# Attention stages of a vision tower on one core: who begins the loads of x and of the residual, and where GpSimd's copies for V stand

## The chip, the cores and the metric

The program runs on one core of a Trainium2 chip. The metric is the device time of one execution in microseconds. The engines are TensorE (PE), VectorE (DVE), ScalarE (ACT), GpSimd (POOL) and SyncE (SP). SP computes nothing; it begins transfers (DMAs). ACT and POOL can begin transfers too, each on a queue of its own.

## The reference

64 images of 3 × 128 × 128 are cut into 64 patches each, so there are 4096 tokens of 192 numbers. A first block embeds them and applies a feed-forward, an attention and the feed-forward again; then come a second attention with a layer norm and a routed feed-forward with a layer norm. Attention is over the 64 tokens of an image, with 12 heads of 16. Cut to the two attentions:

```python
    def sparse_attn(y):                       # first attention, y = ff(x)
        qkv = (y @ qkv_w + qkv_b).reshape(B, nW, WIN, 3, NH, dh)
        q, k, v = (qkv[:, :, :, 0], qkv[:, :, :, 1], qkv[:, :, :, 2])
        scores = jnp.einsum('bwqhd,bwkhd->bwhqk', q, k) * dh ** (-0.5)
        a = jax.nn.softmax(scores, axis=-1)
        o = jnp.einsum('bwhqk,bwkhd->bwqhd', a, v).reshape(B, N, D)
        return o @ proj_w + proj_b
    identity = x
    x = ff(x)
    x = sparse_attn(x)
    x = x + identity
    identity = x
    x = ff(x)
    x = x + identity
...
h = _layernorm(h + _L0_attn_ref(h, L0_attn_w_qkv, ...), axis=-1)   # second attention
h = _layernorm(h + _L0_ffn_ref(h, L0_ffn_Wg, ...), axis=-1)
```

## The kernel before, in words

The program is six stages one after the other, with a barrier between them: patches, feed-forward, attention (names at1), feed-forward with preparation of the experts' weights, attention (at2), routing, experts. Only `att_stage` is touched; it is built twice, and the second time `normed` is true (its output is layer-normed token by token and stored as rows of h).

A stage of attention goes over NT = 8 tiles t of 512 tokens; u = t % 2 says which of two buffers a tile uses. A tile has BLK = 4 slots j of 128 tokens (two images each); n = 4t + j counts slots. Tiles 0 and 1 are written out, tiles 2 to 5 are a hardware loop of two turns, and 6 to 8 are written out again. Each engine has its own program, in which the order of its steps is the order of the code; semaphores join the engines.

What a slot does, and on which engine: PE forms the scores of the slot's 128 tokens (L1146 to L1148) from q and kb; DVE takes the maxima (L1050); PE subtracts them (L1155, `less_max`); ACT takes exp into ee (L972) and a 16-bit copy eh (L975); POOL forms the rest el = ee − eh (L875). One slot later PE transposes eh and el (L1192), and ACT and DVE copy the result to et. Two slots later PE multiplies with V (L1212, from vb); three slots later the normalized output is transposed, copied to ot by ACT (L965, L966) and DVE (L1055, L1058), and multiplied with the output weights, to which the residual res is added on PE too. In the second stage this output product stands in every slot, one slot's tokens each (L85 for `at_pp`), and res of tile t is waited for in slot 3 of tile t. In the first stage it stands in slots 2 and 3 for the tile before (L74, L1223).

Ahead of a tile PE projects x to k and q in three parts (L74 for `at_pq`): part 0 of tile t + 2 in slot 3 of tile t, parts 1 and 2 of tile t + 1 in slots 0 and 1. ACT and DVE bring the result to ks in two halves (high and low). From there SP spreads it by small transfers into kb (L758, 16 partitions each) and q (L765): `place_first` is 16 kb for part 0, `place_rest` is 4 q for part 1 and then 8 kb and 2 q for part 2. The scores of a tile wait for all of these. Between `place_first` and `place_rest` stands SP's load of x for tile t + 2 (L810), and behind `place_rest` its load of the residual (L815); each is 768 KB.

V: PE forms it for the first half of the next tile (v = 0) in slot 2 and for the second (v = 1) in slot 0. ACT and DVE and POOL split it into three 16-bit parts in vt (L933, L1029, L937, L852, L941). Two engines then copy vt to vb: ACT does the images' crossed halves (`place_other`, L750), POOL the other two (`place_own`, L856), i = 0 and i = 1, both in slots 0 and 2.

Of the kernel before, what the change touches and what calls it, by code (L numbers as in the profile page):

```python
# [15 lines left out]
F32 = mybir.dt.float32  # L16
# [12 lines left out]
TILE = 512  # L29
# [580 lines left out]
def att_stage(nc, stored, s_kp, name, state_in, state_res, w_att, cols_d, ident_d, state_out=None, rows_d=None, sel_d=None,  # L610
# [11 lines left out]
    with ExitStack() as ctx:  # L622
# [28 lines left out]
        pp = m.ps("pp", [P, TILE])  # L651
        s_wl, s_wh, s_c0, s_c, s_id = (m.sem(n) for n in ("w_lo", "w_hi", "biases_loaded", "consts_loaded", "ident"))
        s_w = m.sems("w_loaded", 4)
        s_x, s_res = m.sems("x_loaded", 2), m.sems("res_loaded", 2)
        s_one, s_pl, s_pre = m.sem("one"), m.sems("kq_placed", 3), m.sem("preloaded")
        s_qk, s_qkh, s_qkl = m.sem("qk"), m.sem("qk_hi"), m.sem("qk_lo")
        s_v, s_va, s_vr, s_vb2, s_vr2, s_vc, s_vpa, s_vpp = (m.sem(n) for n in
# [52 lines left out]
        def value_of(t, j):  # L710

            if j == 1 and not (isinstance(t, int) and not 1 <= t < NT):
                return t, 1
            if j == 3 and not (isinstance(t, int) and t >= NT - 1):
                return t + 1, 0
            return None

        def value_before(t, j):

# [47 lines left out]
        with nc.Block() as block:  # L767

            @block.sync
            def _(sp):  # L770
                w_d = w_att.rearrange("p (a b) -> p a b", a=2)
                sp.dma_start(part(wraw, 0), part(w_d, 0)).then_inc(s_w[0], 16)
                sp.dma_start(x[:, 0].bitcast(F32), state_in[:, :, 0:TILE]).then_inc(s_x[0], 16)
                sp.dma_start(cols[:], cols_d).then_inc(s_c0, 16)
                for k in range(1, WCH):
                    sp.dma_start(part(wraw, k), part(w_d, k)).then_inc(s_w[k], 16)
                sp.dma_start(idraw, ident_d[0]).then_inc(s_c, 16)
                sp.dma_start(idf[:], ident_d[1]).then_inc(s_c, 16)
                if normed:
                    sp.dma_start(rows[:], rows_d).then_inc(s_c, 16)  # L780
                    sp.dma_start(sel[:], sel_d).then_inc(s_c, 16)
                sp.dma_start(x[:, 1].bitcast(F32), state_in[:, :, TILE:2 * TILE]).then_inc(s_x[1], 16)
                for to, src in preload:
                    sp.dma_start(to[:], src).then_inc(s_pre, 16)
                def made(t, j):
                    n = 3 * t + j + 1
                    sp.wait_ge(s_qkl, n if isinstance(t, int) else sp.snap(n))

                def place_first(t, u):

                    read = BLK * (t - 1)
                    need(sp, s_sc, read if isinstance(t, int) else sp.snap(read))
                    made(t, 0)
                    place_k(sp, u, 0, 0, 0, s_pl[0])
                    place_k(sp, u, 0, 1, TOK, s_pl[0])

                def place_rest(t, u):

                    made(t, 1)
                    place_q(sp, u, 1, 0, 0, s_pl[1])  # L800
                    place_q(sp, u, 1, 1, TOK, s_pl[1])
                    if not at_start(t):
                        made(t, 2)
                        place_k(sp, u, 2, 2, 0, s_pl[2])
                        place_q(sp, u, 2, 2, TOK, s_pl[2])

                def load_x(t, u):

                    sp.wait_ge(s_v, 2 * (t - 1))
                    sp.dma_start(x[:, u].bitcast(F32), state_in[:, :, bass.ds(t * TILE, TILE)]).then_inc(s_x[u], 16)  # L810

                def load_res(t, u):

                    need(sp, s_pj, (t - 1) * (4 if normed else 2))
                    sp.dma_start(res[:, u].bitcast(F32), state_res[:, :, bass.ds(t * TILE, TILE)]).then_inc(s_res[u], 16)  # L815

                def body(t, u):
                    if not (isinstance(t, int) and t >= NT - 1):
                        place_first(t + 1, 1 - u)
                    if not (isinstance(t, int) and t >= NT - 2):  # L820
                        load_x(t + 2, u)
                    if not (isinstance(t, int) and t >= NT - 1):
                        place_rest(t + 1, 1 - u)
                    load_res(t, u)

                place_first(0, 0)
                place_rest(0, 0)
                body(0, 0)
                body(1, 1)
                with sp.Fori(0, 2) as i:  # L830
                    body(2 * i + 2, 0)
                    body(2 * i + 3, 1)
                body(6, 0)
                body(7, 1)
                if preload:
                    sp.wait_ge(s_pre, 16 * len(preload))

            @block.gpsimd
            def _(pool):
# [27 lines left out]
                def slot(t, u, j):  # L867
# [8 lines left out]
                    if normed and not (isinstance(n, int) and not 3 <= n < LASTS + 3):  # L876
                        pool.wait_ge(s_ve, n - 2)
                        nc.gpsimd.tensor_tensor(rstd[:], ve[:], half[:], ALU.pow).then_inc(s_rt, 1)
                    if value_of(t, j):
                        second_rest(*value_of(t, j))  # L880
                    if value_before(t, j):
                        tv, v = value_before(t, j)
                        for i in range(2):
                            if i == 1 and normed and not (isinstance(n, int) and n < 4):
                                pool.wait_ge(s_rt, n - 2)
                            place_own(n, tv, u, v, i)
                    if with_norm:
                        pool.wait_ge(s_oh, n - 3)
                        pool.dma_start(hidden[bass.ds((n - 4) * P, P), :], out[:, j % 2]).then_inc(s_st[j % 2], 16)
# [21 lines left out]
            def _(act):  # L911
# [37 lines left out]
                def slot(t, u, j):  # L949
# [33 lines left out]
                        value_third(*value_before(t, j))  # L983
                    if value_before(t, j):
                        place_other(*value_before(t, j), u)
                    if j == 2 and not (isinstance(t, int) and t >= NT - 1):
                        value_first(t + 1, 0)
                    if j == 0 and not (isinstance(t, int) and not 1 <= t < NT):
# [125 lines left out]
            def _(pe):  # L1114

                def project(t, u, j):
                    xs = (x[:, u, 0], x[:, u, 1], x[:, u, 2])
                    if j == 0:
                        need(pe, s_x[u], 8 * (t - u) + 16)

                    first = isinstance(t, int) and t == 0
                    need(pe, s_qkl, j - 1 if first else 3 * t + j)
                    to = projected(t, j)[:].rearrange("p (i s n) -> p i s n", i=2, n=TOK)
                    product_fm(nc, to, WK, slice(P * j, P * j + P), tuple(by_image(k) for k in xs)).then_inc(s_qk, 1)

                def values(t, u, v):
                    need(pe, s_vr, 2 * t + v)
# [41 lines left out]
                def slot(t, u, j):  # L1169
# [45 lines left out]
                    if not normed and j >= 2 and not at_start(t):  # L1215
# [1 line left out]
                        pe.wait_ge(s_otl, 2 * BLK * t)  # L1217
                        need(pe, s_ol, 2 * (t - 1) + a)
                        if a == 0:
                            need(pe, s_res[uu], 8 * (t - 1 - uu) + 16)  # L1220
                        product_fm(nc, pp[:], WO, slice(P * a, P * a + P), (ot[:, uu, 0], ot[:, uu, 1], ot[:, uu, 2]), last=False)
                        if a == 0:
                            nc.tensor.matmul(pp[:], idr[:, 0], res[:, uu, 0], start=False, stop=False)  # L1223
# [4 lines left out]
                    if normed:  # L1228
                        if not (isinstance(n, int) and not 3 <= n < LASTS + 3):
# [1 line left out]
                            pe.wait_ge(s_otl, 2 * (n - 2))  # L1231
                            need(pe, s_y, n - 3)
                            if j == 3:
                                need(pe, s_res[uu], 8 * (t - uu) + 16)
                            product_tm(nc, pp[:, 0:D], tuple(ot[:, uu, k, at] for k in range(3)), WO, slice(0, D), last=False)
                            nc.tensor.matmul(pp[:, 0:D], res[:, uu, 0, at], idr[:, 0], start=False, stop=False)
                            nc.tensor.matmul(pp[:, 0:D], res[:, uu, 1, at], idr[:, 0], start=False, stop=False)
# [531 lines left out]
```

## Time and profile before

| | |
|---|---|
| median of 3 runs | 1143.62 us (1142.86 to 1149.32) |
| profiled execution, own time | 1144.89 us |
| its span | 1143.3 us |
| busy: PE, DVE, ACT, POOL | 915.0, 681.5, 548.0, 379.0 us |
| share of the span | 80%, 60%, 48%, 33% |
| mean granted clock of TensorE | 0.905 of full |

The span is the stretch from the first to the last instruction in the profile. Times in rows are microseconds from the span's start. The first attention stage lies between about 258 and 505 us, the second between about 660 and 930 us.

### The profile page before, as it was taken

The page shows a single profiled execution, that of the slowest core. Times are in us where ns is not written, and L with a number is a line of the kernel's source. Part 1 is how long each engine was busy: PE and PEld are TensorE (multiplying, and loading weights), DVE is VectorE, ACT ScalarE, POOL GpSimd, SP SyncE. Part 2 cuts the span into 40 slices and gives each one's busy share as a digit, 9 for nine tenths or more (in the row PEclk, how much of TensorE's full clock was granted, in tenths as well). Part 3 has the DMA queues.
Part 4 walks back from the last instruction along what each step waited for, and adds up shares of the span by engine and source line. Part 5 has one row for each costly group of instructions (what it writes and reads, how often), then busy time and mean ns, then how long its engine had stood idle before and what let it go on. Part 6 is the DMA issues. An engine that isn't in the chain of part 4 may idle for free. (4 is left out here: it accounts for less than half of the span.)

```text
span 1143.3 us, 22352 instructions
## 1 busy us (share of the span) xinstructions
PE 915.0 (80%) x7162; PEld 789.6 (69%) x7162; DVE 681.5 (60%) x1587; ACT 548.0 (48%) x910; POOL 379.0 (33%) x398
## 2 busy tenths in 40 slices
PE   4894799964698999837999836899998844899991
PEld 4884588853587888726888625888888833788890
DVE  3996455531366676624666413676777742688883
ACT  3341333323477887813443225575776503655540
POOL 1342000013244555610212133465666610033333
PEclk9997799996899999977999967898999965999995
DMA  6342576425445556315557353454554004656641
GB/s 257 146 185 110 189 258 235 156 83 148 112 119 142 143 155 176 99 56 153 208 208 252 117 167 84 119 126 122 138 141 129 16 20 162 252 197 225 245 172 30
DMA packets 113611, 172.86 MB, mean 151 GB/s; under 512 B 61952, under 2 KB 71744, under 8 KB 108544
## 3 DMA queue, kind: packets, MB, share of 16 engines
q1 hardware_dynamic: 101888, 138.62, 39.3%
q0 software_dynamic: 11328, 33.11, 8.2%
q8 instruction: 39, 0.64, 0.2%
q14 instruction: 36, 0.29, 0.1%
q10 hardware_dynamic: 320, 0.20, 0.1%
HBM read 94.21 MB, written 40.85 MB: 118 GB/s over the span
## 5 line engine op out<-in xcount | busy, mean ns | idle before, releaser
L875 POOL TENSOR_TENSOR at_el<-at_ee,at_eh 128x768 f16<-128x768 f32 x64 | 105.5, 1649 | 166.8 <-ACT at_vt L941 123.0
L519 ACT ACTIVATE ff_g<-ff_hid,ff_bias 128x512 f32<-128x512 f32 x96 | 65.6, 689 | 146.9 <-PE ff_hid L78 146.9
L557 DVE CAST ff_gh<-ff_g 128x512 fp32r<-128x512 f32 x96 | 52.8, 550 | 95.9 <-ACT ff_g L519 95.4
L1050 DVE TENSOR_REDUCE at_mx<-at_sc 128x12 fp32r<-128x768 f32 x64 | 61.3, 957 | 47.1 <-PE at_sc L1148 45.8
L1146 PE MATMUL at_sc<-kb,q 128*128 128x256 f32 x192 | 62.2, 324 | 30.0 <-DMA q<-at_ks 23.6
L1212 PE MATMUL at_po<-vb,at_et 128*128 128x68 bf16 x1920 | 71.8, 195 | 11.1 <-DVE at_ot L1058 9.1
L1212 PEld LDWEIGHTS at_po<-vb,at_et 128*128 128x128 f16 x1920 | 64.7, 98 | 21.2 <-issue 18.3
L584 PE MATMUL ff_acc<-ff_gh,ff_wh 128*128 128x512 f32 x192 | 76.5, 398 | 0.2 <-DVE ff_gl L559 0.2
L586 PE MATMUL ff_acc<-ff_gl,ff_wh 128*128 128x512 f32 x192 | 76.1, 396 | 0.0
L585 PE MATMUL ff_acc<-ff_gh,ff_wl 128*128 128x512 f32 x192 | 75.6, 394 | 0.0
L856 POOL TENSOR_TENSOR vb<-at_vt,at_one 64x576 bf16<-64x576 bf16 x64 | 73.1, 1141 | 4.9 <-ACT at_vt L941 2.5
L972 ACT ACTIVATE at_ee<-at_sc 128x768 f32<-128x768 f32 x64 | 51.8, 810 | 44.4 <-PE at_sc L1155 44.2
L323 PE MATMUL pe_emb<-pe_wh,pe_xh 128*128 128x192 f32 x192 | 55.9, 291 | 21.4 <-DVE pe_wl L301 14.4
L1621 PE MATMUL mo_acc<-mo_w,mo_gh 128*128 128x384 f32 x240 | 69.5, 362 | 0.2 <-DVE mo_ya L1559 0.2
L559 DVE TENSOR_TENSOR ff_gl<-ff_g,ff_gh 128x512 fp32r<-128x512 f32 x96 | 66.5, 692 | 3.3
L1522 ACT ACTIVATE mo_g<-mo_hid,mo_w 128x512 f32<-128x512 f32 x60 | 41.1, 685 | 55.2 <-PE mo_hid L78 36.6
L74 PE MATMUL ff_hid<-ff_x,ff_wh 128*128 128x512 f32 x96 | 39.4, 411 | 30.8 <-DMA ff_x<-x 30.8
L1146 PEld LDWEIGHTS at_sc<-kb,q 128*128 128x128 f32 x192 | 38.9, 203 | 34.2 <-issue 25.3
L1433 POOL DMA_DIRECT2D out<-mo_out x76 | 40.6, 534 | 59.3 <-issue 47.7
L1622 PE MATMUL mo_acc<-mo_w,mo_gl 128*128 128x192 f32 x240 | 60.2, 251 | 0.0
L965 ACT ACTIVATE at_ot<-at_po,at_cols 128x128 fp32r<-128x128 f32 x64 | 23.5, 367 | 71.0 <-PE at_po L1179 70.6
L1148 PE MATMUL at_sc<-kb,q 128*128 128x256 f32 x192 | 57.1, 297 | 0.0
(271 smaller groups left out, 2917.9 us busy)
## 6 DMA issues: line engine op xcount, KB each, us to landing
mo_w<-expert_first SPq DMA_DIRECT2D x10, 1539.0 KB, 6.2
mo_w<-expert_second SPq DMA_DIRECT2D x10, 1248.0 KB, 8.4
pe_raw<-patches SPq DMA_DIRECT2D x8, 1536.0 KB, 6.6
ff_x<-x SPq DMA_DIRECT2D x16, 768.0 KB, 6.2
at_res<-x SPq DMA_DIRECT2D x16, 768.0 KB, 5.4
kb<-at_ks SPq DMA_DIRECT2D x368, 32.0 KB, 2.0
q<-at_ks SPq DMA_DIRECT2D x92, 128.0 KB, 5.1
x<-pe_out POOLq DMA_DIRECT2D x8, 768.0 KB, 3.9
```

What stands on the lines that cost most here:

```text
L519: nc.scalar.activation(g[:, n % HB], hid[n % HB][:], ACT.Gelu_apprx_tanh, bias=bias[:, f:f + 1]).then_inc(s_g, 1)
L559: nc.vector.tensor_tensor(gl[:, n % RING], g[:, n % HB], gh[:, n % RING].bitcast(F32), ALU.subtract).then_inc(s_gl, 1)
L584: nc.tensor.matmul(o, w2(wh, f, k), h, start=f == 0, stop=False)
L585: nc.tensor.matmul(o, w2(wl, f, k), h, start=False, stop=False)
L586: last = nc.tensor.matmul(o, w2(wh, f, k), l, start=False, stop=end)
L856: return lambda dst, src: nc.gpsimd.tensor_tensor(dst, src, ones, ALU.mult)
L875: nc.gpsimd.tensor_tensor(el[:, j % 2], ee[:, j % 2], eh[:, j % 2], ALU.subtract).then_inc(s_el, 1)
L1050: nc.vector.tensor_reduce(mx[:], s3, AX.X, ALU.max).then_inc(s_mx, 1)
L1146: nc.tensor.matmul(o_, qh, kh, start=g != 1, stop=False, skip_group_check=True)
L1212: last = nc.tensor.matmul(o_, et[:, j % 2, e, P * hp:P * hp + P], vb[:, uu, :, 3 * jj + v, hp], start=k == 0, stop=k == len(terms) - 1)
L1621: nc.tensor.matmul(o, h, both, start=f == 0, stop=False, skip_group_check=True)
L1622: last = nc.tensor.matmul(o[:, 0], l, both[:, 0], start=False, stop=f == NC - 1, skip_group_check=True)
```

## The change

SP no longer begins x of tiles 2 to 7 and the residual of tiles 2 to 7. ACT does, at the end of its slot 1: in tile t it begins x of tile t + 2 (t up to 5) and then the residual of tile t (t from 2). The residuals of tiles 0 and 1 are begun by SP ahead of the loop, behind the kb and q of tile 0. PE waits on new semaphores for what ACT begins. POOL's copies `place_own` are no longer both in slots 0 and 2: i = 0 stands in slots 0 and 2, i = 1 in slots 1 and 3, ahead of that slot's `second_rest`.

```diff
-        s_x, s_res = m.sems("x_loaded", 2), m.sems("res_loaded", 2)
+        s_x, s_res0 = m.sems("x_loaded", 2), m.sems("first_res_loaded", 2)
+        s_xa, s_res = m.sems("x_loaded_by_act", 2), m.sems("res_loaded_by_act", 2)
...
+        def value_kept(t, j):
+
+            return not (isinstance(t, int) and not 1 <= t < NT)
...
-                def load_x(t, u):
-
-                    sp.wait_ge(s_v, 2 * (t - 1))
-                    sp.dma_start(x[:, u].bitcast(F32), state_in[:, :, bass.ds(t * TILE, TILE)]).then_inc(s_x[u], 16)
-
-                def load_res(t, u):
-
-                    need(sp, s_pj, (t - 1) * (4 if normed else 2))
-                    sp.dma_start(res[:, u].bitcast(F32), state_res[:, :, bass.ds(t * TILE, TILE)]).then_inc(s_res[u], 16)
-
                 def body(t, u):
-                    if not (isinstance(t, int) and t >= NT - 1):
-                        place_first(t + 1, 1 - u)
-                    if not (isinstance(t, int) and t >= NT - 2):
-                        load_x(t + 2, u)
-                    if not (isinstance(t, int) and t >= NT - 1):
-                        place_rest(t + 1, 1 - u)
-                    load_res(t, u)
+                    place_first(t + 1, 1 - u)
+                    place_rest(t + 1, 1 - u)
 
                 place_first(0, 0)
                 place_rest(0, 0)
+                for k in range(2):
+                    sp.dma_start(res[:, k].bitcast(F32), state_res[:, :, k * TILE:k * TILE + TILE]).then_inc(s_res0[k], 16)
                 body(0, 0)
                 body(1, 1)
...
+                    if value_kept(t, j):
+                        if j % 2 and normed and not (isinstance(n, int) and n < 4):
+                            pool.wait_ge(s_rt, n - 2)
+                        place_own(n, t, u, j // 2, j % 2)
                     if value_of(t, j):
                         second_rest(*value_of(t, j))
-                    if value_before(t, j):
-                        tv, v = value_before(t, j)
-                        for i in range(2):
-                            if i == 1 and normed and not (isinstance(n, int) and n < 4):
-                                pool.wait_ge(s_rt, n - 2)
-                            place_own(n, tv, u, v, i)
...
                         place_other(*value_before(t, j), u)
+                    if j == 1 and not (isinstance(t, int) and t >= NT - 2):
+                        act.wait_ge(s_v, 2 * (t + 1))
+                        act.dma_start(x[:, u].bitcast(F32), state_in[:, :, bass.ds((t + 2) * TILE, TILE)]).then_inc(s_xa[u], 16)
+                    if j == 1 and not (isinstance(t, int) and not 2 <= t < NT):
+                        act.wait_ge(s_pj, (t - 1) * (4 if normed else 2))
+                        act.dma_start(res[:, u].bitcast(F32), state_res[:, :, bass.ds(t * TILE, TILE)]).then_inc(s_res[u], 16)
...
-                    if j == 0:
-                        need(pe, s_x[u], 8 * (t - u) + 16)
+                    if j == 0 and isinstance(t, int) and t < 2:
+                        pe.wait_ge(s_x[u], 16)
+                    elif j == 0:
+                        pe.wait_ge(s_xa[u], 8 * (t - u))
...
-                            need(pe, s_res[uu], 8 * (t - 1 - uu) + 16)
+                            residual_loaded(t - 1, uu)
```

SP at the start of the first attention stage before, from tile 0's kb on (kb and q are spread from ks, at_x and at_res are the loads of x and of the residual):

```order
L758 DMA kb<-at_ks 16x512 x16
L765 DMA q<-at_ks 64x8x64 x4
L758 DMA kb<-at_ks 16x512 x16
L810 DMA at_x<-y 128x3x512
L765 DMA q<-at_ks 64x8x64 x4
L758 DMA kb<-at_ks 16x512 x8
L765 DMA q<-at_ks 64x8x64 x2
L815 DMA at_res<-x 128x3x512
```

and in the changed kernel:

```order
L763 DMA kb<-at_ks 16x512 x16
L770 DMA q<-at_ks 64x8x64 x4
L819 DMA at_res<-x 128x3x512 x2
L763 DMA kb<-at_ks 16x512 x16
L770 DMA q<-at_ks 64x8x64 x4
L763 DMA kb<-at_ks 16x512 x8
L770 DMA q<-at_ks 64x8x64 x2
```

Two residuals have moved ahead of tile 1's kb, and x no longer stands between them and tile 1's q.

ACT in the loop of the second attention stage, from the exp of slot 1 to that of slot 2, before:

```order
L972 ACTIVATE at_ee<-at_sc 128x768
L975 CAST at_eh<-at_ee 128x768
L979 COPY at_et<-at_pt 128x768
L937 CAST at_vt<-at_vr 128x2x192
L965 ACTIVATE at_ot<-at_po,at_cols 128x128
L966 ACTIVATE at_ot<-at_po,at_cols 64x128
L970 REGISTER_ALU
L972 ACTIVATE at_ee<-at_sc 128x768
```

and in the changed kernel:

```order
L961 ACTIVATE at_ee<-at_sc 128x768
L964 CAST at_eh<-at_ee 128x768
L968 COPY at_et<-at_pt 128x768
L926 CAST at_vt<-at_vr 128x2x192
L976 REGISTER_ALU
L977 ISA
L977 DMA at_x<-x 128x3x512
L980 ISA
L980 DMA at_res<-x 128x3x512
L954 ACTIVATE at_ot<-at_po,at_cols 128x128
L955 ACTIVATE at_ot<-at_po,at_cols 64x128
```

Both loads stand behind the slot's last work, and slot 2's at_ot and exp behind them.

POOL in the same loop, slots 0 and 1 (at_rstd is the layer norm's power, vb the copies for V, at_vr `second_rest`, h the store of the rows), before:

```order
L875 TENSOR_TENSOR at_el<-at_ee,at_eh 128x768
L877 REGISTER_ALU
L878 TENSOR_TENSOR at_rstd<-at_ve,at_half 128x1
L856 TENSOR_TENSOR vb<-at_vt,at_one 64x36x16 x2
L865 REGISTER_ALU
L888 REGISTER_ALU
L889 ISA
L889 DMA h<-at_out 128x192
L875 TENSOR_TENSOR at_el<-at_ee,at_eh 128x768
L878 TENSOR_TENSOR at_rstd<-at_ve,at_half 128x1
L851 REGISTER_ALU
L852 TENSOR_TENSOR at_vr<-at_vr,at_vt 128x384
```

and in the changed kernel:

```order
L866 TENSOR_TENSOR at_el<-at_ee,at_eh 128x768
L868 REGISTER_ALU
L869 TENSOR_TENSOR at_rstd<-at_ve,at_half 128x1
L847 TENSOR_TENSOR vb<-at_vt,at_one 64x36x16
L877 REGISTER_ALU
L878 ISA
L878 DMA h<-at_out 128x192
L864 REGISTER_ALU
L866 TENSOR_TENSOR at_el<-at_ee,at_eh 128x768
L869 TENSOR_TENSOR at_rstd<-at_ve,at_half 128x1
L847 TENSOR_TENSOR vb<-at_vt,at_one 64x36x16
L842 REGISTER_ALU
```

One of the two copies has moved behind the power of the next slot, ahead of that slot's at_vr.

## Rows read from the trace of the kernel before

**Rows 1.** Table of waits, whole span: total us, times, longest

```profile
PE at_pp L85 <- DMA at_res<-x: 16.4, 7, 7.8
```

**Rows 2.** PE in order of time, first attention stage: start, us, instruction, [idle before <- releaser]

```profile
311.90 0.55 PE L1146 MATMUL at_sc<-kb,q 128*128 128x256 f32 x1 [5.20 <-DMA q<-at_ks]
...
365.45 0.43 PE L1146 MATMUL at_sc<-kb,q 128*128 128x256 f32 x1 [1.89 <-DMA q<-at_ks]
```

**Rows 3.** PE in order of time, second attention stage

```profile
718.74 0.50 PE L85 MATMUL at_pp<-at_wh,at_ot 128*128 128x192 f32 x1 [7.84 <-DMA at_res<-x]
...
720.53 0.47 PE L1146 MATMUL at_sc<-kb,q 128*128 128x256 f32 x1
...
775.40 0.53 PE L85 MATMUL at_pp<-at_wh,at_ot 128*128 128x192 f32 x1 [2.79 <-DMA at_res<-x]
...
804.75 0.33 PE L85 MATMUL at_pp<-at_wh,at_ot 128*128 128x192 f32 x1 [1.00 <-DMA at_res<-x]
...
822.66 1.11 PE L1212 MATMUL at_po<-vb,at_et 128*128 128x68 bf16 x30
...
826.31 0.47 PE L74 MATMUL at_pq<-at_x,at_wh 128*128 128x512 f32 x1
...
831.02 0.36 PE L85 MATMUL at_pp<-at_wh,at_ot 128*128 128x192 f32 x1 [0.96 <-DMA at_res<-x]
...
884.20 0.33 PE L85 MATMUL at_pp<-at_wh,at_ot 128*128 128x192 f32 x1 [1.84 <-DMA at_res<-x]
```

**Rows 4.** SP in order of time, first attention stage: starts of transfers, merged

```profile
279.15 2.77 SPq L765 DMA_DIRECT2D q<-at_ks  x4
...
286.86 10.05 SPq L758 DMA_DIRECT2D kb<-at_ks  x16
296.96 0.62 SPq L810 DMA_DIRECT2D at_x<-y  x1
297.62 2.85 SPq L765 DMA_DIRECT2D q<-at_ks  x4
300.52 7.79 SPq L758 DMA_DIRECT2D kb<-at_ks  x8
308.35 1.33 SPq L765 DMA_DIRECT2D q<-at_ks  x2
```

**Rows 5.** SP in order of time, second attention stage

```profile
689.92 10.92 SPq L758 DMA_DIRECT2D kb<-at_ks  x16
...
734.04 4.99 SPq L758 DMA_DIRECT2D kb<-at_ks  x8
...
826.03 0.62 SPq L815 DMA_DIRECT2D at_res<-x  x1
```

**Rows 6.** Stretches: length, busy of PE, PEld, DVE, ACT, POOL, then PEclk, DMA, GB/s

```profile
776.00:780.00 4.00, 4.00 (x20) 3.97 (x20) 1.05 (x5) 0.00 (x0) 1.30 (x2) 0.50 0.19 46
...
884.00:888.00 4.00, 3.80 (x19) 3.80 (x20) 1.05 (x5) 0.00 (x0) 1.84 (x3) 0.56 0.30 108
```

**Rows 7.** Landing, x in the first stage; below it the residual in the second

```profile
DMA to landing us min/median/max: 5.9/6.2/6.5
...
DMA to landing us min/median/max: 4.8/5.2/7.9
```

**Rows 8.** ACT in order of time, second attention stage

```profile
819.23 0.51 ACT L937 CAST at_vt<-at_vr 128x384 bf16<-128x384 f32 x1
...
822.86 0.81 ACT L972 ACTIVATE at_ee<-at_sc 128x768 f32<-128x768 f32 x1 [1.55 <-PE at_sc L1155]
```

**Rows 9.** The one use of ACT's queue (stage of the experts): min/median/max ns

```profile
L1427 ACTq DMA_DIRECT2D mo_xt<-h x4: 483/484/580, 947.9 to 951.5; - x4
```

**Rows 10.** POOL in order of time, second attention stage

```profile
815.29 2.35 POOL L856 TENSOR_TENSOR vb<-at_vt,at_one 64x576 bf16<-64x576 bf16 x2
818.41 0.61 POOL L889 DMA_DIRECT2D h<-at_out  x1 [0.77 <-POOL vb L856]
...
820.71 0.56 POOL L878 TENSOR_TENSOR at_rstd<-at_ve,at_half 128x1 f32<-128x1 f32 x1
```

More of the change, by code:

```diff
@@ L833, in _ @@
                 body(6, 0)
-                body(7, 1)
                 if preload:
@@ L1124, in project, with residual_loaded @@
                     product_fm(nc, to, WK, slice(P * j, P * j + P), tuple(by_image(k) for k in xs)).then_inc(s_qk, 1)
+                def residual_loaded(t, u):
+                    if isinstance(t, int) and t < 2:
+                        pe.wait_ge(s_res0[u], 16)
+                    else:
+                        pe.wait_ge(s_res[u], 8 * (t - u))
                 def values(t, u, v):
@@ L1233, in slot @@
                             if j == 3:
-                                need(pe, s_res[uu], 8 * (t - uu) + 16)
+                                residual_loaded(t, uu)
                             product_tm(nc, pp[:, 0:D], tuple(ot[:, uu, k, at] for k in range(3)), WO, slice(0, D), last=False)
```

## The prediction

> **What bounds the kernel now.** I read the table of waits first, then the engines in order of time inside the two attention stages, then the granted clock there. TensorE (PE) is busy for 80% of the span, more than any other engine, so a gain must come from the places where it rests. The longest list of them is the wait of the second stage's output product for the residual: seven waits, 16.4 us in all [rows 1]. PE's own order shows them: 7.84 us in tile 0, then 2.79, 1.00, 0.96 and 1.84 among the six others [rows 3]. The residual of a tile is late because SyncE (SP) begins it last: in the tile of 831.02 it is begun at 826.03 [rows 5], and PE, ready at 831.02 − 0.96 = 830.06, goes on 4.99 us after that start. In the first stage the residual isn't waited for. There the first product of a tile (the scores) waits for q: 5.20 us before tile 1 and 1.89 us before tile 3 [rows 2]. That is SP too: 16 kb, x, 4 q, 8 kb and 2 q follow one another from 286.86 to 309.68 with no rest [rows 4], and PE starts 2.22 us after the last of them was begun. Two more things cost time: after a wait of 2.79 us the granted clock is 0.50 (1.2 GHz) from 776 to 780, and after one of 1.84 us it is 0.56 from 884 to 888 [rows 6].
>
> **The change part by part.**
>
> *SP no longer begins x and the residual.* Each such start takes SP 0.62 us [rows 4]. The two residuals that SP still begins lie behind tile 0's q, whose starts end at 279.15 + 2.77 = 281.92, and ahead of tile 1's kb, which cannot start before 286.86 [rows 4]: 1.24 us in a gap of 4.94, so I cost them at nothing; without the gap they would be 1.24 us a stage.
>
> *First stage, tile 1.* Without x in SP's row the sum is 286.86 + 10.05 (16 kb) + 2.85 (4 q) = 299.8. The eight kb that follow took 7.79 us here, where x and four q had just been begun [rows 4], and 4.99 us in a tile where SP had rested before them [rows 5]. With x gone from this queue the second is nearer, though the four q stay; I take 5.7. Then 1.33 for two q and 2.22 to land give 309.0, so PE starts 2.9 us sooner (0.8 with 7.79, 3.6 with 4.99). About 2.3 us of wait stay (PE is free at 311.90 − 5.20 = 306.70), so I count no better clock here.
>
> By the Trainium skill, page "DMA: Bandwidth & Descriptors", section "Issuing engines are not separate DMA queues", starting transfers from several engines saves only the time that it takes to start them, as all run on the same 16 DMA engines. By that the eight kb stay at 7.79 us, here and in the next term but one, and the whole sum below would be 4.2 us smaller (a time of about 1126). No run here shows it yet for ACT's queue.
>
> *First stage, tile 3.* The wait of 1.89 us goes, since SP is ahead by more than it from tile 1 on (0 if the earlier tiles move forward just as far).
>
> *Second stage, tile 0 to 1.* The residual of tile 0 is there long before, so PE goes on at 718.74 − 7.84 = 710.90; its product took 720.53 − 718.74 = 1.79 us [rows 3], so it is ready for tile 1's scores at 712.7. What is late next is q again: 689.92 + 10.92 [rows 5] + 2.85 + 5.7 + 1.33 + 2.22 = 712.9. Tile 1 starts at 712.9 in place of 720.53: 7.6 us (5.5 with 7.79 for the eight kb, 7.8 with 4.99).
>
> *Second stage, the other six waits:* 16.4 − 7.8 = 8.6 us. Tile 1's residual is loaded at the start. From tile 2 on ACT begins it in slot 1: its last work of that slot ends at 819.23 + 0.51 = 819.74 [rows 8], x is begun first (0.62), so the residual is begun near 820.5, 9.5 us ahead of the need at 830.06. Each by itself on SP's queue, the residual took 5.2 us to land and x 6.2 [rows 7]. No row shows one right behind the other on one queue. If the two times simply added up, it would land at 819.9 + 11.4 = 831.3, 1.2 us late, and five tiles would keep 6 us of waiting. Two transfers that share the engines overlap in their fixed parts, so I take all 8.6 us, with 2.6 as the low end.
>
> *The clock.* From 775.40 to 804.75 it is 29.35 us, from there to 831.02 26.27; less the waits that end them (1.00 and 0.96), 28.35 and 25.31 [rows 3]. The 3.0 us between are the half clock after the wait of 2.79. After 884.20, 4 us at 0.56 cost 1.8. If the waits go, both go: 4.8 us (0 if some wait of that size stays).
>
> *ACT's two starts.* They lie behind the slot's last work and ahead of at_ot. On ACT's queue a start took 0.48 us [rows 9], on SP 0.62: 1.0 to 1.24 us in each of slots 1 that have both. Behind them are at_ot and then exp (ee), which waits 1.55 us for PE's less_max [rows 8]. That wait hides them; if it were gone they would cost up to 1.24 us in each of 16 tiles, 20 us. The two semaphores ACT waits on here (V's products of slot 0, the output product of two tiles before) are long given by then, so ACT doesn't stop. I take 0, at most 3.
>
> *x begun later.* SP began x in tile slot 0 to 1; ACT does it at the end of slot 1, and PE's projection in slot 3 reads it: 826.31 − 819.74 = 6.57 us, of which some 0.2 go into the start. x took 5.9 to 6.5 us to land [rows 7], with four q begun right behind it on the same queue. So it is just in time: 0, and the first rival is what happens if it isn't. In tile 0, whose slots hold less work, x may come late, but there PE waits for tile 1's q anyway.
>
> *GpSimd's copies.* Their number and length stay (a pair took 2.35 us [rows 10]); the second of a pair moves behind the next slot's el and, in the second stage, behind the power for rstd. That one ends at 820.71 + 0.56 = 821.27 [rows 10]. A step on GpSimd that waited for GpSimd's own work began 818.41 − 817.64 = 0.77 us after it [rows 10]. Then the copy ends at 821.27 + 0.77 + 1.18 = 823.2, and PE's product with V, which wants it in the next slot, began at 822.66 [rows 3]: 0.56 us late in each of seven tiles, 3.9 us, which I take (0 if the own wait is short). The other copy of a tile is wanted a slot's work later than it is done. The shorter run of slot 0 lets slot 1's el begin earlier, but PE doesn't wait for it there: 0. In the first stage there is no power ahead of the copy: 0, at most the same 3.9.
>
> *Sum:* 2.9 + 1.9 + 7.6 + 8.6 + 4.8 − 3.9 = 21.9 us off 1144.89, the profiled execution's own time: 1123.0. The median of the three runs shown is 1.27 under that execution, so I forecast **1122 us**.
>
> **The rivals.**
>
> *x comes late (slower).* Behind x now lies the residual, 768 KB more, and SP's kb and q as well as GpSimd's store of the first stage run at the same time. For it: only some 6.4 us from start to need. Against it: x landed in 6.5 us at worst with four q right behind it, and the residual in 4.8 at best. It decides from a landing of about 8.5 us on: 2.1 us of waiting and about half of the 3.0 us of clock that followed the wait of 2.79, in tiles 1 to 5 of both stages, 10 × 3.6 = 36 us: 1158 us. Below about 6.4 us it costs nothing.
>
> *The residual stays late, or the gain is taken back (about the same).* The residual queues behind x, 6.0 of the 8.6 us stay, and with them the clock's 4.8: 1122 + 10.8 = 1133 us. For it: both go out at once, on one queue. Against it: 9.5 us for what took 5.2.
>
> *ACT's starts aren't hidden.* If ACT, not PE, sets the pace of slots 1 and 2, 16 × 1.24 = 20 us go back: 1142 us. For it: ACT gets work in both stages. Against it: the 1.55 us that it waits just behind them.
>
> **How the numbers follow.** The forecast has 0.75, the late residual 0.14, uncovered starts 0.05, late x 0.06. A change of under 1% (11.4 us) can't be told from none, so the bounds of the chances are 1132.2 and 1155.1. The late residual lies at the lower one and is split; so faster 0.81, same 0.13, slower 0.06. The range: with every term at its good end and some of the clock that follows the waits of 7.84 and 5.20 us it is 1113; towards slow it takes in the late residual and some of ACT's starts: 1136.
>
> **What would show it.** Right: no wait of PE for the residual after the second stage's tile 0; tile 1 of that stage begun near 712.9 us from the span's start (less what the first stage gains), tile 1 of the first near 309; eight kb in under 6 us; the clock at 1.00 where 776 to 780 was; PE's product with V in slot 2 of the second stage waiting some 0.5 us for GpSimd's copy. Wrong: PE waiting for x in slot 3, ACT's exp no longer waiting for PE in slot 2, or the eight kb still at 7.8 us.

## The result and the profile after

The changed kernel takes 1117.19 us (median of 4 runs, 1115.4 to 1120.8) against 1145.05 of the kernel before beside it: a ratio of 0.9756, 95% interval 0.9717 to 0.9795. The profiled execution took 1120.8 us, its span 1119.2; before it was 1143.3.

First the table of waits, PE's rows on transfers and on the copies for V (total us, times, longest):

```profile
PE at_sc L1149 <- DMA q<-at_ks: 18.0, 3, 9.4
PE at_pq L74 <- DMA at_x<-y: 16.1, 3, 14.8
PE at_sc L1149 <- DMA kb<-at_ks: 3.0, 2, 1.5
PE at_po L1215 <- POOL vb L847: 1.6, 3, 1.1
```

A wait for the residual, 16.4 us before [rows 1], is no longer in the table at all. Of the 18.0 us for q, 9.42 and 7.92 are the starts of the two stages. A wait for x is new: 16.1 less the 14.79 with which the first stage begins, so 1.3 us in two places. The two waits put down to kb are waits for q: the last q for tile 1 was begun at 306.33 in the first stage and at 705.26 in the second and landed 2.5 and 3.6 us later, 0.25 us ahead of PE's starts at 309.11 and 709.08 below. The kb that the table names were begun behind these q, for tile 2.

PE in order of time, the places that [rows 2] and [rows 3] showed:

```profile
309.11 0.35 PE L1149 MATMUL at_sc<-kb,q 128*128 128x256 f32 x1 [1.47 <-DMA kb<-at_ks]
358.39 0.38 PE L1149 MATMUL at_sc<-kb,q 128*128 128x256 f32 x1 [0.65 <-DMA q<-at_ks]
...
428.31 0.49 PE L74 MATMUL at_pq<-at_x,at_wh 128*128 128x512 f32 x1 [0.68 <-DMA at_x<-y]
...
709.08 0.36 PE L1149 MATMUL at_sc<-kb,q 128*128 128x256 f32 x1 [1.54 <-DMA kb<-at_ks]
...
888.79 1.09 PE L1215 MATMUL at_po<-vb,at_et 128*128 128x68 bf16 x30 [1.11 <-POOL vb L847]
```

Tile 1 of the first stage starts at 309.11, and its first product takes 0.35 us, not 0.55: the granted clock is full there (1.00 from 308 to 312). In the second stage no tile but the first two waits for a transfer. GpSimd's copy of slot 1 there stands right behind the power (GpSimd in order of time):

```profile
827.03 0.56 POOL L869 TENSOR_TENSOR at_rstd<-at_ve,at_half 128x1 f32<-128x1 f32 x1 [0.29 <-DVE at_ve L1041]
827.67 1.15 POOL L847 TENSOR_TENSOR vb<-at_vt,at_one 64x576 bf16<-64x576 bf16 x1
```

It begins 0.08 us after the power's end, and none of the loop's tiles waits for it.

SP in order of time, tile 1 of both stages, against [rows 4] and [rows 5]:

```profile
296.61 2.98 SPq L770 DMA_DIRECT2D q<-at_ks  x4
299.63 5.97 SPq L763 DMA_DIRECT2D kb<-at_ks  x8
305.64 1.34 SPq L770 DMA_DIRECT2D q<-at_ks  x2
...
696.59 2.78 SPq L770 DMA_DIRECT2D q<-at_ks  x4
699.41 5.12 SPq L763 DMA_DIRECT2D kb<-at_ks  x8
```

The eight kb take 5.97 and 5.12 us, with no x ahead of them in the queue.

To see how much is waiting and how much is clock, take each attention stage from its first product for `at_pq` to the start of its last for `at_pp` and compare PE's busy time. Stretches of the kernel before, both stages (length, then PE's busy time with its count, PEld, DVE, ACT, POOL, granted clock, DMA share, GB/s):

```profile
264.10:503.60 239.50, 198.61 (x2139) 168.48 (x2139) 135.95 (x282) 163.49 (x286) 113.26 (x97) 0.92 0.47 127
667.10:924.20 257.10, 218.94 (x2409) 198.36 (x2409) 168.34 (x453) 155.29 (x271) 142.23 (x152) 0.91 0.43 111
```

and of the changed kernel:

```profile
263.80:496.50 232.70, 196.00 (x2138) 165.45 (x2138) 136.26 (x282) 164.07 (x286) 113.54 (x97) 0.93 0.49 133
662.40:899.00 236.60, 212.03 (x2408) 191.38 (x2408) 167.90 (x453) 155.62 (x271) 142.59 (x152) 0.94 0.44 120
```

The stages are 6.8 and 20.5 us shorter. The same products take 2.6 and 6.9 us less (198.61 to 196.00, 218.94 to 212.03); it goes with the granted clock, 0.92 to 0.93 and 0.91 to 0.94. PE's rest shrinks by 4.2 and 13.6 us. The rest of the program, where nothing was changed, took 3.2 us longer in this execution (span: 24.1 us shorter, stages: 27.3). The half clock around the wait of 7.84 us for the residual is mostly gone (stretches of the second stage, before and after):

```profile
714.00:724.00 10.00, 5.26 (x22) 5.06 (x23) 2.19 (x7) 0.61 (x2) 1.46 (x2) 0.50 0.48 136
```

```profile
709.00:713.00 4.00, 3.92 (x16) 3.50 (x16) 1.78 (x5) 0.62 (x2) 1.53 (x3) 0.57 0.21 51
713.00:717.00 4.00, 4.00 (x63) 3.82 (x61) 2.10 (x5) 3.25 (x5) 0.00 (x0) 1.00 0.22 53
```

ACT in order of time, one slot 1 of the first stage and one of the second, with the two starts:

```profile
370.21 0.56 ACTq L977 DMA_DIRECT2D at_x<-y  x1
370.55 0.51 ACT L926 CAST at_vt<-at_vr 128x384 bf16<-128x384 f32 x1
370.95 1.49 ACTq L980 DMA_DIRECT2D at_res<-x  x1
372.54 0.37 ACT L954 ACTIVATE at_ot<-at_po,at_cols 128x128 fp32r<-128x128 f32 x1 [1.48 <-issue]
...
373.56 0.81 ACT L961 ACTIVATE at_ee<-at_sc 128x768 f32<-128x768 f32 x1 [0.41 <-PE at_sc L1158]
...
825.82 0.60 ACTq L980 DMA_DIRECT2D at_res<-x  x1
...
829.24 0.81 ACT L961 ACTIVATE at_ee<-at_sc 128x768 f32<-128x768 f32 x1 [1.54 <-PE at_sc L1158]
```

Behind the starts ACT still waits for PE, 0.41 and 1.54 us. The second start of the first stage is the dearer one, 1.49 us. The start of x, at 370.21, comes before the cast at 370.55 that stands ahead of it in the program.

### The profile page after: what moved, and what is told of

Its sections match the earlier page's. It is cut to its first block and busy times, and to the rows that moved or that the text cites. A ratio compares the mean times of both kernels' runs of the same rounds, so it can differ in the third digit from the quotient of the medians.

```text
span 1119.2 us, 22345 instructions
## 1 busy us (share of the span) xinstructions
PE 911.0 (81%) x7162; PEld 783.6 (70%) x7162; DVE 681.6 (61%) x1587; ACT 549.0 (49%) x910; POOL 379.7 (34%) x398
## 5 line engine op out<-in xcount | busy, mean ns | idle before, releaser
L1149 PE MATMUL at_sc<-kb,q 128*128 128x256 f32 x192 | 60.5, 315 | 27.4 <-DMA q<-at_ks 18.0
L325 PE MATMUL pe_emb<-pe_wh,pe_xl 128*128 128x192 f32 x192 | 55.9, 291 | 0.0
L324 PE MATMUL pe_emb<-pe_wl,pe_xh 128*128 128x192 f32 x192 | 55.9, 291 | 0.0
```

The lines of the kernel that those rows point to most:

```text
L1149: nc.tensor.matmul(o_, qh, kh, start=g != 1, stop=False, skip_group_check=True)
```

## The experiments

My theory: the second stage gains because the residual is begun earlier, the first because nothing but the small transfers stands in SP's row, and the clock comes back with the waits. The rivals: GpSimd's split has a share in it; it is the separate queue that counts and not the time of the start; ACT's starts and x have slack that I don't see, or cost that I don't count. Lengths of the stages are taken as above, in us, in one profiled execution each:

| kernel | median us | ratio to before, 95% | stage 1 | stage 2 |
|---|---|---|---|---|
| before | 1142.7 to 1145.1 | | 239.5 | 257.1 |
| changed | 1117.19 | 0.9717 to 0.9795 | 232.7 | 236.6 |
| split alone | 1147.65 | 1.0018 to 1.0062 | 240.9 | 257.8 |
| loads alone | 1118.88 | 0.9749 to 0.9823 | 233.1 | 237.3 |
| residual alone | 1130.11 | 0.9830 to 0.9920 | 242.5 | 239.6 |
| x alone | 1126.28 | 0.9803 to 0.9915 | 230.0 | 248.1 |
| both by SP, early | 1142.73 | 0.9981 to 1.0021 | 245.7 | 244.9 |
| starts in slot 2 | 1187.47 | 1.0352 to 1.0434 | 263.9 | 271.7 |
| starts ahead of eh | 1122.10 | 0.9788 to 0.9887 | 234.8 | 236.9 |
| first kb by ACT | 1114.44 | 0.9706 to 0.9792 | 232.6 | 232.9 |
| residual mixed | 1116.52 | 0.9720 to 0.9782 | 230.7 | 238.2 |
| mixed, kb by ACT | 1113.51 | 0.9713 to 0.9781 | | |
| the same, x in slot 0 | 1113.78 | 0.9695 to 0.9755 | 228.7 | 234.8 |
| mixed, x in slot 0 | 1110.06 | 0.9682 to 0.9736 | 228.4 | 234.1 |

The profiled execution of the kernel without entries was its longest, 1130.81 us; its stages are not compared, and its median is that of the other five. The rest of the program, the same in all, took 645.8 to 650.3 us in the executions with entries (span less the two stages), and the second stage, the same code in the changed and the residual-mixed kernel, 236.6 and 238.2: differences of 1 to 2 us between stages can be chance.

**GpSimd's split alone**, in the kernel before:

```diff
+                    if value_kept(t, j):
...
+                        place_own(n, t, u, j // 2, j % 2)
...
-                            place_own(n, tv, u, v, i)
```

> The kernel before with GpSimd's split alone: SyncE keeps both loads. My theory: the split is next to nothing, because what I priced at 3.9 us (the product with V in slot 2 waiting for the copy behind the power) measured 1.4 us in two waits in the changed kernel, so 1143 to 1148 us. Rival, the split is the unpriced gain by which the change came out 4.8 us under the forecast: about 1140. Rival, the price of the prediction holds: 1149.

**The loads alone**, the reverse of it in the changed kernel:

> The changed kernel with GpSimd's copies back in pairs in slots 0 and 2: the loads alone. My theory: within 3 us of the changed kernel's 1117, all of the gain. Rival, the split gives some 5 us: 1122. Rival, the split costs its 3.9 us: 1113.

Alone the split costs 2 to 7 us; beside the moved loads it can't be told from nothing (1118.88 without it, 1117.19 with it). So the loads carry the gain, and the rival with 5 us for the split falls by the medians; a share of a few us is within the intervals. The rival that the prediction's 3.9 us hold is not excluded by the time of the split alone. Where the split is alone the trace has (table of waits):

```profile
PE at_pt L1194 <- POOL at_el L879: 5.6, 12, 1.0
PE at_po L1214 <- POOL vb L860: 1.7, 3, 1.2
PE at_sc L1148 <- DMA q<-at_ks: 26.1, 6, 9.6
```

PE waits 1.7 us for the copies, and 1.7 less for el than the 7.3 of the kernel before, so on GpSimd itself it is even. q is waited for 2.5 us longer (23.6 before). Why is open: no run varied it further.

**The residual alone** (x back on SP between the sixteen kb and the four q):

```diff
                     place_first(t + 1, 1 - u)
+                    if not (isinstance(t, int) and t >= NT - 2):
+                        load_x(t + 2, u)
                     place_rest(t + 1, 1 - u)
...
```

> The residual as in the changed kernel, x back on SyncE between the first kb and the first q. My theory: the seven waits of the second stage go (8.6 us and 4.8 of clock), the start of its tile 1 is then held by q with eight kb of 7 to 8 us, so about 5 us of the 7.6; the first stage keeps its waits of 5.2 and 1.9 for q: 1145 less 18, so 1127 us, and eight kb at over 7 us. Rival, the moved x and not the residual gives most: over 1135. Rival, x in that row is harmless and the residual's start is all: under 1120.

**x alone** (the residual back at the end of SP's row):

```diff
                     place_rest(t + 1, 1 - u)
+                    load_res(t, u)
...
```

> x as in the changed kernel, the residual back at the end of SyncE's row. My theory: the first stage gains its 4.8 us; in the second the residual is begun 0.6 to 3 us sooner than before, so tile 0 still waits about 5 us for it, the waits of 1 and 1.8 us shrink, that of 2.8 stays in part: 1145 less 8 to 14, so 1131 to 1137 us. Rival, x in SyncE's row was the whole trouble: under 1122, with no wait for the residual over 1 us.

Measured: 1130.11 and 1126.28. The first is near the 1127 expected; the second lies under the 1131 to 1137 by its median, since the first stage gained 9.5 us there and not 4.8. SP in order of time, tile 1 of the second stage, with the residual alone:

```profile
705.11 0.60 SPq L815 DMA_DIRECT2D at_x<-x  x1
705.76 2.85 SPq L770 DMA_DIRECT2D q<-at_ks  x4
708.65 7.79 SPq L763 DMA_DIRECT2D kb<-at_ks  x8
```

and with x alone:

```profile
692.05 2.98 SPq L770 DMA_DIRECT2D q<-at_ks  x4
695.08 5.15 SPq L763 DMA_DIRECT2D kb<-at_ks  x8
```

The disputed eight kb cost 7.79 us with x ahead of them and 5.15 without. With x alone the table of waits still has the residual:

```profile
PE at_pp L85 <- DMA at_res<-x: 8.7, 3, 4.5
```

With the residual alone there is no such row, and the second stage has 17.5 of its 20.5 us. So the residual's earlier start carries the second stage; x alone gives 9.0 there, so the two gains overlap. The first stage goes the other way: in one execution each, the residual alone makes it 3.0 us longer, x alone 9.5 shorter, more than the 6.8 of both together. Nothing waits for the residual there; begun in slot 1 it is in the way of the small transfers. From 330 to 470 us the median q took 5.1 us to land before and 5.9 with the residual alone moved, 4.9 with x alone moved and 5.3 with both.

**Both loads by SP, between the first kb and the first q of the next tile:**

```diff
                     place_first(t + 1, 1 - u)
+                    if not (isinstance(t, int) and t >= NT - 2):
+                        load_x(t + 2, u)
+                    if not (isinstance(t, int) and t < 2):
+                        load_res(t, u)
                     place_rest(t + 1, 1 - u)
...
```

> The changed kernel, but SyncE begins both loads, x and right behind it the residual, between the first kb and the first q of the next tile: as early as ScalarE did, on the old queue. My theory: what counts for the second stage is the time at which the residual is begun, so its waits go there as with ScalarE; what counts for the first is that nothing stands in SyncE's row, so q is late there by more than before: the first stage some 4 us longer than before, the second some 16 shorter, 1133 us in all. Rival, the separate queue is what helps: the residual waits behind SyncE's small transfers and PE still waits for it, over 1140.

Nothing is gained in all: 1142.73, ratio 0.9981 to 1.0021. Yet PE no longer waits for the residual, on SP's queue either: the rival's reason is wrong, its time is right. What eats the gain is SP's row, one tile of the first stage and one of the second:

```profile
346.77 0.65 SPq L815 DMA_DIRECT2D at_x<-y  x1
347.70 0.60 SPq L820 DMA_DIRECT2D at_res<-x  x1
348.42 6.50 SPq L770 DMA_DIRECT2D q<-at_ks  x4
355.04 7.48 SPq L763 DMA_DIRECT2D kb<-at_ks  x8
...
842.53 3.87 SPq L770 DMA_DIRECT2D q<-at_ks  x4
846.52 8.24 SPq L763 DMA_DIRECT2D kb<-at_ks  x8
```

The same tiles' four q took 3.93 and 2.73 us in the changed kernel, their eight kb 5.71 and 5.34; here it is 6.50 and 3.87, 7.48 and 8.24. Right behind 1.5 MB begun on the same queue, SP's starts take longer in sum. The first stage is 13 us longer than in the changed kernel, the second 8.3. So the early start of the residual isn't enough; where the loads stand to SP's small transfers counts as much. I had expected 1133, so I had priced that at some 16 us where it is 25.5 (1142.73 against 1117.19).

That it is the queue is not shown, for the order in time differs too: here both loads are begun ahead of the four q, in the changed kernel behind the first of them or later. For x one tile tells the two apart, tile 1 of the second stage in the run with ACT's starts ahead of eh (below). ACT's start, then SP's:

```profile
695.46 0.60 ACTq L964 DMA_DIRECT2D at_x<-x  x1
```

```profile
695.48 3.02 SPq L770 DMA_DIRECT2D q<-at_ks  x4
698.55 7.45 SPq L763 DMA_DIRECT2D kb<-at_ks  x8
```

x is on ACT's queue there, 0.02 us ahead of the first q, and the eight kb still take 7.45 us. In the changed kernel x of the same tile is begun at 696.91, 0.32 us behind the first q, and they take 5.12. So in this tile the order counted and not the queue. No run has ACT begin both loads ahead of the four q, so for the two together it stays open.

**Both starts of ACT in slot 2,** one slot later:

```diff
-                    if j == 1 and not (isinstance(t, int) and t >= NT - 2):
+                    if j == 2 and not (isinstance(t, int) and t >= NT - 2):
```

> The changed kernel with both starts of ScalarE at the end of slot 2 instead of slot 1. My theory: x then comes 5 to 6 us after PE wants it in slot 3, in six tiles of each stage, and half clock follows: 12 times 5.5 of wait and 2 to 3 of clock, 1190 to 1215 us, with the longest waits of PE on x. Rival, x has slack that I don't see: under 1140.

1187.47 us. One of twelve waits, PE in order of time, and the clock behind it (stretch):

```profile
366.12 0.74 PE L74 MATMUL at_pq<-at_x,at_wh 128*128 128x512 f32 x1 [5.04 <-DMA at_x<-y]
```

```profile
366.00:370.00 4.00, 3.88 (x19) 2.99 (x19) 0.51 (x1) 0.69 (x1) 0.00 (x0) 0.57 0.67 194
```

The waits are 54.4 us in all, 4.5 each, and the two stages are 66.3 us longer than in the changed kernel: each costs a further 1.0 us. Both are less than expected, and the time lies just under the 1190 to 1215. One slot later, x turns the gain into a loss of 4%.

**ACT's starts between the exp and eh of slot 1,** where no wait for PE covers them:

```diff
+                        if j == 1 and not (isinstance(t, int) and t >= NT - 2):
...
                         act.wait_ge(s_ex, n + 1)
                         need(act, s_t, n - 1)
                         nc.scalar.copy(eh[:, j % 2], ee[:, j % 2]).then_inc(s_eh, 1)
...
```

> The changed kernel with ScalarE's starts between the exp and the 16-bit copy of slot 1, where no wait for PE can hide them. My theory: the starts are free only by where they stand; here they hold eh and so GpSimd's el and PE's transposes by 0.6 to 2 us in each slot 1, and the time grows by 10 to 20 us: 1127 to 1137, with more waiting of PE for el. Rival, ScalarE has slack everywhere in the slot: under 1121.

1122.10, between the two expectations: 5 us above the changed kernel, with intervals that just overlap. PE's waits for el go from 5.7 to 8.4 us and those for the copies for V from 1.6 to 4.1 (table of waits):

```profile
PE at_pt L1195 <- POOL at_el L866: 8.4, 16, 1.0
PE at_po L1215 <- POOL vb L847: 4.1, 11, 1.1
```

The starts there are felt in these waits, but by the medians they cost a fourth of the 20 us that the prediction set for uncovered starts.

**Eight of a stage's first sixteen kb by ACT,** behind its three projections:

```diff
...
                 for j in range(3):
                     project(0, 0, j)
+                act.wait_ge(s_qkl, 1)
+                place_k(act, 0, 0, 1, TOK, s_pl[0])
```

> The changed kernel, and ScalarE begins eight of the sixteen kb of a stage's tile 0, behind its three projections, while SyncE begins the other eight and the q. My theory: the first scores of a stage, which wait 9.4 and 8 us for the last q, come 4 to 5 us sooner in each stage, so 1108 to 1110 us. Rival, ScalarE's work for V of tile 0 is held up by its starts and PE waits for that, or the transfers and not the starts set the time: 1117 or more.

1114.44, not to be told from the changed kernel. The wait for q at the starts of the stages has shrunk from 9.42 and 7.92 to 1.46 and 0.80 us, and another has come, for V (table of waits):

```profile
PE at_pv L85 <- DVE at_vr L1027: 12.3, 2, 6.2
```

The first scores come 18.81 and 18.44 us after the stage's first product, against 20.77 and 19.51: 2.0 and 1.1 us sooner, not 4 to 5. The rival's reason, the wait for V, is there; its 1117 or more is not.

**The residual by SP in the first stage alone:**

```diff
-                    if j == 1 and not (isinstance(t, int) and not 2 <= t < NT):
+                    if normed and j == 1 and not (isinstance(t, int) and not 2 <= t < NT):
...
```

> The changed kernel, with the residual of the first stage alone back at the end of SyncE's row; ScalarE begins x in both stages and the residual in the second. My theory: in the first stage nothing waits for the residual, and begun early it only slows SyncE's small transfers; so this stage takes its 230.0 us of the run with x alone in place of 232.7, and the second the 236.6 of the changed kernel: 1114 to 1115 us. Rival, the difference between those two runs is chance or is eaten by waits for x: 1117.

1116.52: the time can't tell it from the changed kernel. The first stage is 2.0 us shorter in the trace, near the run with x alone and hardly more than chance, and five waits for x of 0.34 to 1.38 us stand in it.

**ACT's eight kb moved behind its second part of V,** in the mixed kernel:

```diff
                     value_second(0, v)
+                    if v == 0:
+                        act.wait_ge(s_qkl, 1)
+                        place_k(act, 0, 0, 1, TOK, s_pl[0])
                     value_third(0, v)
```

> The kernel of the mixed residual, and ScalarE begins eight of the first sixteen kb of a stage, now behind its second part of V for tile 0, where it otherwise rests 5.5 us for GpSimd. My theory: in the run with these starts ahead of V they gained 2 to 4 us at the first scores and lost much of it because PE waited 6.2 us for V twice; here that wait is gone and the first scores come some 4 us sooner in each stage: 1106 to 1108 us. Rival, three queues at once slow each other's transfers: 1112 or more.

**and x begun in slot 0:**

```diff
-                    if j == 1 and not (isinstance(t, int) and t >= NT - 2):
...
+                    if j == 0 and not (isinstance(t, int) and t >= NT - 2):
```

> The same, with ScalarE's start of x at the end of slot 0 instead of slot 1. My theory: the waits of PE for x in the first stage (0.4 to 1.7 us, four times in the run with x alone) and the half clock behind them go, since x then has a slot more to land: 3 to 4 us under the run without this step. Rival, x now runs beside SyncE's kb and q and makes them late: no gain, or more waiting for q.

1113.51 and 1113.78. The first theory falls, and its rival's time came. The second kernel shows why: ACT's starts in order of time, then SP's, then PE's first scores, second stage:

```profile
667.14 5.58 ACTq L763 DMA_DIRECT2D kb<-at_ks  x8
```

```profile
670.99 1.34 SPq L829 DMA_DIRECT2D at_res<-x  x2
```

```profile
681.13 0.55 PE L1165 MATMUL at_sc<-kb,q 128*128 128x256 f32 x1 [11.41 <-DMA kb<-at_ks]
```

ACT has begun its last kb by 672.72, but PE is held for kb until 681.13, 8.4 us later. SP, done with its own small transfers, has begun two residuals at 670.99, 1.5 MB that run beside ACT's kb. In the first stage, without residuals there, the same step is 4.5 us (277.59 to 282.11). No run moved the residuals alone, but the traces bear them out: here ACT's last kb begun ahead of them, at 670.50, landed in 4.9 us, the two begun behind, at 671.33 and 671.97, in 8.1 and 9.1. In the run with ACT's kb ahead of V the last was begun at 672.03, ahead of the first residual at 674.18, and landed in 3.9. With x in slot 0 the table of waits keeps no wait for x but the two with which the stages begin, yet by the medians no time was gained: the rival had the time, but not the reason.

**x in slot 0 without ACT's kb,** in the mixed kernel; `place_first` is SP's alone again:

```diff
-                    if v == 0:
-                        act.wait_ge(s_qkl, 1)
-                        place_k(act, 0, 0, 1, TOK, s_pl[0])
```

> The kernel of the mixed residual with ScalarE's start of x at the end of slot 0, and all of the first kb back on SyncE. My theory: in the last run ScalarE's eight kb began behind half a microsecond of each other but landed late (in the second stage the first scores came 22.1 us after the stage's first product, 19.2 without them), while the earlier x took away all waits for x; so without those eight kb the second stage takes some 232 us and the first 229 to 230, against 236.6 and 232.7 in the changed kernel: 1109 to 1111 us. Rival, x in slot 0 helps only in the trace and not in the time: 1114 or more.

1110.06 us, ratio 0.9682 to 0.9736: as expected, and the lowest of all, 7 us under the changed kernel (the intervals overlap from 0.9717 to 0.9736). Its stages are 4.3 and 2.5 us shorter than those of the changed kernel. The last expectation's words on ACT's kb mean that one was begun every 0.7 us.

## Why the prediction was right, and where its sizes were off

It forecast 1122 us with a range of 1113 to 1136; 1117.19 came, on the mechanism named for the residual; the reason given for the eight kb holds only in part. Of its signs of being wrong one showed, PE waiting for x in slot 3, but for 1.3 us in all. By its steps:

- *SP no longer begins x and the residual; tile 1 of the first stage.* Forecast 309.0, measured 309.11. The eight kb, taken at 5.7 between 4.99 and 7.79, measured 5.97 and 5.12, and 7.79 in the run that puts x back. The size was right; the reason, that x had left SP's queue, is in part luck: ACT happened to begin x 1.33 and 0.32 us behind the first q of these two tiles, and in the run where it began x 0.02 us ahead of it, still on its own queue, the eight kb took 7.45. The two residuals ahead of tile 1 took 1.34 us in SP's gap, near the 1.24 reckoned.
- The Trainium skill, page "DMA: Bandwidth & Descriptors", section "Issuing engines are not separate DMA queues", says that starting transfers from several engines saves only the time of starting them, which is usually small. Here it isn't small: the same two loads begun by SP give 1142.73 us and begun by ACT 1117.19, and SP's next starts are longer in the first; how much of it is the queue and how much the order is open. Of what the prediction drew from the page, eight kb at 7.79 us with x begun by ACT, the 5.97 and 5.12 say no and the tile with 7.45 yes. The runs agree with the section's other half, that all transfers interleave on the same engines: with x on ACT's queue the median q from 330 to 470 us lands in 5.3 us where ACT begins the residual too, and in 4.9 where SP begins it late.
- *First stage, tile 3:* 0.65 of 1.89 us stays (term 1.9, measured 1.2).
- *Second stage, tile 0 to 1.* From the stage's first product to the scores of tile 1 it was 53.44 us and is 46.66: 6.8 us, forecast 7.6. What is late next is q, as named.
- *The other six waits:* all 8.6 us went; right behind x the residual landed in 7.9 to 9.5 us in four tiles of the second stage, not in the 11.4 of a plain sum. In the first stage it took 10.1 to 11.7 in four tiles, the plain sum or nearly, but there nothing waits for it.
- *The clock.* This term was mis-sized: forecast 4.8 us, measured 9.5 by PE's busy time (2.6 and 6.9). I counted none in the first stage, since about 2.3 us of wait were to stay; 1.47 stayed and the clock was full behind it. In the second stage I left the half clock behind the wait of 7.84 us to the range; it lasted the 10 us from 714 to 724 and is now under 4.
- *GpSimd's copies.* This term was mis-sized too: forecast a loss of 3.9 us, measured 1.6 of waiting, given back by 1.6 less waiting for el. Its step that failed is the own wait behind the power, taken as 0.77 us from the row of a store: it measured 0.08, and no tile of the loop waits. The three waits, 0.2 to 1.1 us, are behind the loop. Alone, without the loads, the split did cost 2 to 7 us; that cause is open.
- *x begun later: just in time.* 1.3 us of waits in two places of the first stage. ACT's six x landed there in 7.4 us at the median (5.5 to 8.5) and in 5.0 to 6.2 in the second. That the term is nothing is in part luck: in four tiles of the first stage x took more than the 6.57 us reckoned from start to need (7.2 to 8.5), but there the need came 7.7 to 8.0 us after the start. ACT begins x before the end of the slot's last work and not behind it, 0.85 and 1.0 us before in the two tiles read. The first rival's decisive point was near: its worst landing is the 8.5 us named, but in one tile.
- *ACT's two starts: hidden.* 0.41 to 1.55 us of waiting for PE are left behind them; with the cover taken away they cost some 5 us by the medians, not 20.

The span is 24.1 us shorter where the sum said 21.9. The clock was 4.7 us short and GpSimd 3.9 too dear; x, the small waits that stayed and the 3.2 us that the untouched stages took longer go the other way. The rest of the distance to the median is the execution that was profiled, at 1120.8 the longest of four.

## What to carry to other kernels

Ask of a late load both when it is begun and which small transfers are begun right behind it: here the early start alone, ahead of them on their queue, gained nothing, and taking only the other load off that queue left half of the waits. Where nothing waits for a load, it can stay late: here, begun early, it slowed what is waited for. And price a removed wait with the clock behind it.

## What the runs showed of the hardware

- One start of a kb took SP 0.59 us at the median (368 starts), 2.93 at most in the run with the residual alone and 3.82 at most in the run with both loads by SP.
- Eight kb took SP 7.45 us where a load of 768 KB had been begun on another queue 0.02 us ahead of the q in front of them, and 5.12 us where it was begun 0.32 us behind the first q.
- ACT's start of x took 0.55 to 0.70 us. That of the residual took 1.30 to 1.49 us in the four tiles of the first stage where it stood right behind x, 0.56 and 0.59 in the two without x, and 0.56 to 0.60 in the second stage, with x or without. Why is open.
- Two of ACT's starts of x were made 0.85 and 1.0 us before the end of the cast that stands ahead of them in the program (370.21 against 371.06, 825.10 against 826.12).
- A kb of 32 KB lands in 2.0 to 2.2 us at the median of every run, but beside 1.5 MB begun on another queue PE had the last of them 8.4 us after ACT's last start.
- Behind a rest of PE of 1.47 us the granted clock stayed full (308 to 312 us: 1.00), behind one of 1.54 us it was 0.57 (709 to 713), though both ended at tile 1 of a stage.
